# Query and key projections of an attention head as seven block products instead of eight

### What is the reference?

```python
x = x + attn(cond(x, cond_128, ...), Wq, bq, Wk, bk, Wv, bv, Wo, bo, gq, gk)

def attn(hidden, ...):                # hidden: cond mixes the 32 rows of each sequence
    q = rms_norm(hidden @ Wq + bq, gq)    # (64, 32, 512) @ (512, 4096); norm over all 4096
    k = rms_norm(hidden @ Wk + bk, gk)
    v = hidden @ Wv + bv                  # 32 heads of 128
    a = softmax(q_head @ k_head.T / sqrt(128))    # per sequence and head, 32 x 32
    return concat(a @ v_head) @ Wo + bo
```

### What does the change do?

Per head, the weights [Wq | Wk] are cut into 2 x 2 blocks (halves of the inner dimension by q, k) and the transposed hidden states into 2 x 2 blocks (halves of the inner dimension by the two chunks of rows). The product of the two is formed with seven block products of 6 matmuls (2 inner blocks x 3), in Winograd's form of Strassen's scheme. Four sums of hidden blocks (`hbt`) are formed once per half; four sums of weight blocks are formed per head on GpSimd (`adds`); ScalarE now writes the rounded part of the weights (`high`) and GpSimd the residue (`low`). VectorE and ScalarE combine the products (`s1`, `s15`, `u2`) as they leave PSUM. The larger buffers push the scores out of SBUF: each head's scores go to a DRAM scratch and are loaded again, two heads at a time, for softmax. The bias of the output rows is added in slices inside the head loop.

```diff
+    scd = nc.dram_tensor("score_scratch", (HALVES * HEADS, P, HG * SEQ), f32).ap()
...
-        hTh = sb("hTh", [P, KT, HROWS], f32r, attn)
-        hTl = sb("hTl", [P, KT, HROWS], f32r, attn)
-        sc = sb("sc", [P, HEADS * HG * SEQ], f32, attn)
+        hbm = sb("hbm", [P, 2, 4, 2, CHUNK], f32r, attn)
+        scin = sb("scin", [P, 2, 2 * HG * SEQ], f32, attn)
+        scs = [sb(f"scs{i}", [P, HG * SEQ], f32, attn) for i in range(2)]
+        raw = [sb(f"raw{i}", [P, 8, HALFK], f32, attn) for i in range(2)]
...
 sync:
+                def head_in(n, s):
+                    sp.wait_ge(s_lo, 2 * n + 2 * (base - 1))
+                    sp.dma_start(raw[s][:, 2:6, :]..., wqk[bass.ds(n, 1)]...).then_inc(s_raw[s], 16)
+                def scores_out(n, s):
+                    sp.wait_ge(s_sev, n + base + 1)
+                    sp.dma_start(scd[bass.ds(n + base, 1)]..., scs[s][:]).then_inc(s_scd[s], 16)
...
 gpsimd, in each head (before: split() of 1024 columns by two operations):
+            def adds(h, n, s):
+                r, tt = raw[s], nc.gpsimd.tensor_tensor
+                base = 4 * h * HEADS
+                pool.wait_ge(s_raw[s], 8 * n + (16 * (h * PIECES // 2 + 1) - 8 * s))
+                tt(r[:, 0, :], r[:, 3, :], r[:, 5, :], ALU.add).then_inc(s_add, 1)
+                tt(r[:, 6, :], r[:, 2, :], r[:, 3, :], ALU.subtract).then_inc(s_add, 1)
+                pool.wait_ge(s_add, 4 * n + base + 1)
+                tt(r[:, 1, :], r[:, 0, :], r[:, 2, :], ALU.subtract).then_inc(s_add, 1)
+                pool.wait_ge(s_add, 4 * n + base + 3)
+                tt(r[:, 7, :], r[:, 4, :], r[:, 1, :], ALU.subtract).then_inc(s_add, 1)
+            def low(h, n, s):
+                for part, (a, b) in enumerate(((slice(0, 3), slice(0, 3)), (slice(4, 8), slice(3, 7)))):
+                    pool.wait_ge(s_hi, 2 * n + 2 * h * HEADS + part + 1)
+                    nc.gpsimd.tensor_tensor(wset(s, 1)[:, b, :], raw[s][:, a, :], rnd(wset(s, 0)[:, b, :]),
+                                            ALU.subtract).then_inc(s_lo, 1)
+                def step(n, s):
...
+                        low(h, n + 1, 1 - s)
...
+                        adds(h, n + 2, s)
...
 tensor (before: proj() and scores()):
+            def product(bank, s, w, b, first, last):
+                for kt in range(2):
+                    c = slice(kt * HD, (kt + 1) * HD)
+                    for j, (a, m) in enumerate(((0, 0), (1, 0), (0, 1))):
+                        op = mm(ps[:, bank, :], wset(s, a)[:, w, c], b[:, m, kt, :], start=first and kt == 0 and j == 0,
+                                stop=last and kt == 1 and j == 2, skip_group_check=True)
+                return op
+            def head(h, n, s):
...
+                    pe.wait_ge(s_lo, 2 * N + 1)
...
+                    product(XB[s], s, W_A11, B[B11], True, False).then_inc(s_p[1], 1)
...
+                    pe.wait_ge(s_c22, N)
+                    product(YB[1 - s], 1 - s, W_A22, T[T4], False, True).then_inc(s_p[4], 1)
...
+                        pe.wait_ge(s_c12, N - 1)
...
+                    product(ZB[s], s, W_S1, T[T1], True, False).then_inc(s_p[5], 1)
...
+                        pe.wait_ge(s_c21, N - 1)
...
+                    product(YB[s], s, W_S2, T[T2], True, False).then_inc(s_p[6], 1)
+                    pe.wait_ge(s_lo, 2 * N + 2)
+                    pe.wait_ge(s_s1, N + 1)
+                    product(XB[s], s, W_A12, B[B21], False, True).then_inc(s_p[2], 1)
...
+                    for ready in (s_c11, s_q12, s_c22, s_c21):
+                        pe.wait_ge(ready, N)
...
+                    pe.wait_ge(s_s15, N + 1)
+                    product(ZB[s], s, W_S4, B[B22], False, True).then_inc(s_p[3], 1)
+                    pe.wait_ge(s_u2, N + 1)
...
+                    product(YB[s], s, W_S3, T[T3], False, False).then_inc(s_p[7], 1)
...
 scalar, in each head (before: four squares, four evacuations of 512 columns):
+                        fn(sq[:, 1, c1], qk[1][1 - s][:, c1], ACT.Square)
+                        act.wait_ge(s_p[1], N + 1)
+                        fn(s1[s][:], ps[:, XB[s], :], ACT.Copy).then_inc(s_s1, 1)
+                            act.wait_ge(s_add, 4 * N + 8)
+                            high(n + 1, 1 - s, 0)
+                        act.wait_ge(s_c21, N)
+                        fn(sq[:, 1, c0], qk[1][1 - s][:, c0], ACT.Square).then_inc(s_sqk, 1)
+                        high(n + 1, 1 - s, 1)
...
+                    fn(sq[:, 0, c0], ps[:, XB[s], :], ACT.Square, bias=bq)
+                    fn(qk[0][s][:, c0], ps[:, XB[s], :], ACT.Identity, bias=gb, scale=g).then_inc(s_c11, 1)
+                    act.wait_ge(s_c12, N + 1)
+                    fn(sq[:, 0, c1], qk[0][s][:, c1], ACT.Square).then_inc(s_sqq, 1)
+                    fn(qk[0][s][:, c1], qk[0][s][:, c1], ACT.Copy, scale=g).then_inc(s_q12, 1)
...
 vector, ahead of the heads of a half:
+                tt(hf[:, 0, :], hf[:, 2, :], hf[:, 0, :], ALU.subtract).then_inc(s_t, 1)
+                tt(hf[:, 2, :], hf[:, 3, :], hf[:, 2, :], ALU.subtract).then_inc(s_t, 1)
+                tt(hf[:, 3, :], hf[:, 3, :], hf[:, 0, :], ALU.subtract).then_inc(s_t, 1)
+                low(1, T1)
+                tt(hf[:, 1, :], hf[:, 1, :], hf[:, 3, :], ALU.subtract).then_inc(s_t, 1)
+                low(2, T2)
...
 vector, in each head (before: four sums of squares of 512 columns, the scores' evacuation):
+                        stt(qk[1][1 - s][:, c1], ps[:, YB[1 - s], :], bk, s15[:], ALU.add, ALU.add).then_inc(s_c22, 1)
+                            tt(acc[:, 0, :], acc[:, 0, :], sq[:, 0, :], ALU.add).then_inc(s_acq, 1)
+                        stt(qk[1][1 - s][:, c0], ps[:, YB[1 - s], :], bk, s1[1 - s][:], ALU.add, ALU.add
+                            ).then_inc(s_c21, 1)
+                        tt(s15[:], ps[:, ZB[s], :], s1[s][:], ALU.add).then_inc(s_s15, 1)
+                        tt(u2[:], ps[:, YB[s], :], s1[s][:], ALU.add).then_inc(s_u2, 1)
+                            tt(acc[:, 1, :], acc[:, 1, :], sq[:, 1, :], ALU.add).then_inc(s_ack, 1)
+                        ts(scs[1 - s][:], ps[:, S0 + 1 - s, 0:HG * SEQ], 1.0, None, ALU.mult).then_inc(s_sev, 1)
+                        bias_out(bass.ds(16 * n, SEQ))
+                        stt(qk[0][s][:, c1], ps[:, ZB[s], :], bq, u2[:], ALU.add, ALU.add).then_inc(s_c12, 1)
```

More of the change, by code:

```diff
@@ L110, in program @@
         phase = ExitStack()
+        hbt = sb("hbt", [P, 2, 4, 2, CHUNK], f32r, phase)
+        inner = ExitStack()
+        hf = sb("hf", [P, 4, 2 * CHUNK], f32, inner)
+        inner.close()
         acc = sb("acc", [P, 2, HROWS], f32, phase)
+        sq = sb("sq", [P, 2, HROWS], f32, phase)
+        s1 = [sb(f"s1{i}", [P, CHUNK], f32, phase) for i in range(2)]
+        s15 = sb("s15", [P, CHUNK], f32, phase)
+        u2 = sb("u2", [P, CHUNK], f32, phase)
         qk = [[sb(f"{n}T{i}", [P, HROWS], f32, phase) for i in range(2)] for n in "qk"]
-        sq = [sb(f"sq{i}", [P, CHUNK], f32, phase) for i in range(4)]
         phase.close()
@@ L128, in program @@
         smr = sb("smr", [P, 2 * HG], f32, phase)
+        woh = [sb(f"woh{i}", [P, PIECE], f32r, phase) for i in range(2)]
+        wol = [sb(f"wol{i}", [P, PIECE], f32r, phase) for i in range(2)]
+        xin = sb("xin", [P, HG * DM], f32, phase)
         phase.close()
@@ L177, in program @@
         s_htl = sem("s_htl")
-        s_proj = sem("s_proj")
-        s_pev = sem("s_pev")
-        s_acc = sem("s_acc")
+        s_add = sem("s_add")
+        s_hi = sem("s_hi")
+        s_lo = sem("s_lo")
+        s_hf = sem("s_hf")
+        s_t = sem("s_t")
+        s_th = sem("s_th")
+        s_tl = sem("s_tl")
+        s_p = [sem(f"s_p{i}") for i in range(8)]
+        s_s1 = sem("s_s1")
+        s_s15 = sem("s_s15")
+        s_u2 = sem("s_u2")
+        s_c11 = sem("s_c11")
+        s_c12 = sem("s_c12")
+        s_q12 = sem("s_q12")
+        s_c22 = sem("s_c22")
+        s_c21 = sem("s_c21")
+        s_sqq = sem("s_sqq")
+        s_sqk = sem("s_sqk")
+        s_acq = sem("s_acq")
+        s_ack = sem("s_ack")
+        s_scd = [sem("s_scd0"), sem("s_scd1")]
+        s_scl = [sem("s_scl0"), sem("s_scl1")]
+        s_xy = sem("s_xy")
+        s_bo = sem("s_bo")
         s_sc = sem("s_sc")
@@ L214, in program @@
         VB, Y0, S0, O0 = (0, 1, 6, 7), 2, 4, 4
+        XB, ZB, YB = (2, 1), (3, 6), (0, 7)
+        B11, B12, B21, B22 = range(4)
+        T1, T4, T3, T2 = range(4)
+        W_S1, W_S2, W_A11, W_A12, W_A22, W_S3, W_S4 = range(7)
         def rnd(t):
@@ L252, in there, with run_heads, first, done @@
             return k >= 0 and not (isinstance(i, int) and SL * i + k >= GROUPS)
+        def run_heads(eng, step):
+            for n in range(4):
+                step(n, n % 2)
+            with eng.Fori(2, HEADS // 2) as i:
+                for s in range(2):
+                    step(2 * i + s, s)
+            step(HEADS, 0)
+        def first(n, k):
+            return isinstance(n, int) and n < k
```

(230 more changed lines are left out.)

159 lines of the change are left out of this document (58 added, 101 removed).

### What does the profiler show before the change?

The page is one execution under the profiler, slowest core; times in us unless marked ns, Lnnn a source line. Parts: engine busy times, 40 slices in busy tenths (PEclk is TensorE's granted clock), DMA queues, the critical chain, the costliest instruction groups (busy, mean ns, idle before and its releaser), DMA issues.

```text
span 1760.7 us, 32542 instructions
## 1 busy us (share of the span) xinstructions
PE 1692.5 (96%) x11973; PEld 1357.5 (77%) x11980; DVE 920.4 (52%) x1632; ACT 628.4 (36%) x1356; POOL 621.4 (35%) x296
## 2 busy tenths in 40 slices
PE   5999999998999999999999999999899999999966
PEld 5888888887888888888888888887788888888611
DVE  6432332336666676666432232224766676676566
ACT  3444444443323223223444444444223323223311
POOL 3433433447322443322233433445343342242012
PEclk8999999999999999999999999999999999999988
DMA  3111111112111111102211111112111110110798
GB/s 125 39 47 48 45 39 48 48 36 84 28 33 36 48 48 36 48 13 72 85 48 48 44 39 48 48 36 72 37 49 37 48 36 26 45 48 1 181 222 224
DMA packets 37062, 102.99 MB, mean 58 GB/s; under 512 B 3728, under 2 KB 3856, under 8 KB 37008
## 3 DMA queue, kind: packets, MB, share of 16 engines
q1 hardware_dynamic: 36720, 101.20, 20.1%
q0 software_dynamic: 144, 0.79, 0.1%
q10 hardware_dynamic: 144, 0.26, 0.1%
HBM read 93.85 MB, written 8.39 MB: 58 GB/s over the span
## 4 chain that ended last, share of the span: by engine, by line
PE 91%; DVE 4%; DMA 2%; SPq 2%; issue 1%; ACT 1%; ACTq 0%; DVEq 0%
PE ps L472 40%; PE ps L585 20%; PE ps L554 19%; PE ps L569 6%; PE ps L484 2%; DMA xim<-x_scratch 2%; SPq L307 1%; PE ps L600 1%; PE ps L510 1%; DVE bdb L818 0%; DVE sma L900 0%; SPq L315 0%; DVE mean L881 0%; PE ps L537 0%; DVE sma L910 0%
## 5 line engine op out<-in xcount | busy, mean ns | idle before, releaser
L472 PE MATMUL ps<-hTh,wv 128*128 128x512 f32 x2048 | 637.7, 393 | 4.3 <-issue 4.0
L858 DVE TENSOR_TENSOR acc<-acc,sq 128x512 f32<-128x512 f32 x248 | 211.8, 854 | 498.7 <-ACT qT L679 264.4
L472 PEld LDWEIGHTS ps<-hTh,wv 128*128 128x128 f32 x2048 | 379.6, 188 | 84.8 <-issue 6.2
L472 PE MATMUL ps<-hTl,wv 128*128 128x512 f32 x1024 | 398.9, 390 | 0.0
L554 PE MATMUL ps<-wv,hTh 128*128 128x512 f32 x1024 | 362.0, 397 | 5.3 <-ACT vt L708 5.3
L360 POOL TENSOR_TENSOR wv<-raw,ones 128x1024 fp32r<-128x1024 f32 x96 | 183.4, 1910 | 486.6 <-PE ps L472 471.3
L722 ACT ACTIVATE oh<-ps,bvp 128x128 fp32r<-128x128 f32 x512 | 159.7, 363 | 500.9 <-PE ps L569 500.9
L675 ACT ACTIVATE sq<-ps,hcur 128x512 f32<-128x512 f32 x256 | 176.5, 689 | 416.1 <-PE ps L472 410.0
L940 DVE SCALAR_TENSOR_TENSOR ol<-ps,cst,oh 128x128 fp32r<-128x128 f32 x512 | 155.8, 346 | 237.1 <-ACT oh L722 236.0
L363 POOL TENSOR_TENSOR wv<-raw,wv 128x1024 fp32r<-128x1024 f32 x96 | 255.3, 2659 | 7.5
L360 POOL TENSOR_TENSOR woh<-raw,ones 128x1024 fp32r<-128x1024 f32 x32 | 62.4, 1950 | 508.3 <-PE ps L585 508.3
(11 more groups left out here) (104 smaller groups left out, 1324.7 us busy)
## 6 DMA issues: line engine op xcount, KB each, us to landing
raw<-wqk SPq DMA_DIRECT2D x64, 512.0 KB, 3.6
raw<-wvo SPq DMA_DIRECT2D x64, 512.0 KB, 3.6
xim<-x_scratch SPq DMA_DIRECT2D x64, 256.0 KB, 14.1
sc<-x SPq DMA_DIRECT2D x2, 2048.0 KB, 10.0
xg<-x_scratch SPq DMA_DIRECT2D x16, 256.0 KB, 14.5
out<-zo SPq DMA_DIRECT2D x16, 256.0 KB, 13.3
x_scratch<-yacc SPq DMA_DIRECT2D x1, 2048.0 KB, 8.4
x_scratch<-yacc SPq DMA_DIRECT2D x2, 1024.0 KB, 9.1
```

What stands on the lines that cost most here:

```text
L472: last = mm(ps[:, m, :], a[s][:, w], b[:, kt, c * CHUNK:(c + 1) * CHUNK], start=kt == 0 and j == 0, stop=kt == KT - 1 and j == 2)
L858: tt(a, a, sq[m][:], ALU.add).then_inc(s_acc, 1)
```

### What were the times without the change?

| | |
|---|---|
| median of 3 runs | 1758.73 us (1757.54 to 1763.41) |
| span of the profiled execution | 1760.7 us |
| its own device time | not listed apart from the runs above |
| busy: TensorE | 1692.5 us, 96% |
| busy: VectorE, ScalarE, GpSimd | 920.4 us, 628.4 us, 621.4 us |
| chain of waits, TensorE lines | L472 (projections) 40%, L585 20%, L554 19%, L569 6%, L484 (scores) 2% |
| 4 stages of TensorE, granted clock | 0.99 in 60 to 440 us, 1.00 to 880, 0.99 in 940 to 1300 |

### What happened to the run time?

Change in run time: -1.8%.

The kernel after takes 1729.13 us (median of 4 runs, 1726.55 to 1732.82) against 1759.78 us before: a ratio of 0.9821, 95% interval 0.9802 to 0.9839. The prediction was 1697 us, 1680 to 1740. The time fell inside the range, and the gain of 31 us is half of the 62 us forecast.

What follows compares the result with a forecast made beforehand. The prediction took TensorE to remain the limit, with other engines fitting a period of about 10.5 us. It summed 1758.7 - 87 + 25 = 1697 us, between 1680 and 1740 eight times in ten.

Steps and rivals of the forecast that it cites:

- 87 and 25: Whole kernel: 87 us saved by fewer projection matmuls over 64 heads; 25 us added by start, end and loop turns.
- TensorE sets the pace, 6 matmuls less are 1.36 us a head, 87 us in all.: Head stage: TensorE's matmuls set the period; removing 6 of 48 at 0.23 us saves 87 us over 64 heads.
- The other engines fit under a period of about 10.5 us, with the loop of GpSimd and ScalarE the nearest to it.: Per head: GpSimd 7.8 us, ScalarE about 7, VectorE 7.5 to 9; GpSimd-ScalarE mutual waits about 9.3 us, under the period.
- The strongest rival, GpSimd's small sums at 1.5 us each: Head loop: GpSimd-ScalarE loop takes 12.3 us a head, time ends near 1815 us; slower outcome given chance 0.06.
- Before the first head about 8 us of waiting per half.: Start of each half: building four input sums and evacuating each tile twice costs about 8 us of waiting.
- the double evacuation: Before each half's first head: each tile is evacuated twice, counted within the about 8 us of waiting.
- After the last head 3 us more per half.: End of each half: one product, its evacuation, square and sum follow each other, about 3 us more than before.
- The score traffic is prefetched two pairs ahead and costs nothing.: Score transfers: prefetched two pairs ahead, so they were claimed to add no time.
- Three microseconds for more loop turns.: Whole kernel: some 3 us added for more loop turns, part of the 25 us of costs.
- No other loss in the sum.: Whole kernel: the sum's 25 us held only the two new stretches per half, 22 us together, and loop turns, 3 us.

### Why was the prediction right about the saving and had under half of the losses?

The main cause of the measured outcome: one of eight block products less per head is worth 88 us on TensorE (with the eighth product put back the kernel took 1817.26 us against 1729.13), and the rest of the change costs 57 us (1817.26 against 1759.78 before). The difference is the gain of 31 us. The prediction had 87 and 25. That the time still lay in its range is owed to the width of the range, and not to the sum of the losses.

- *TensorE sets the pace, 6 matmuls less are 1.36 us a head, 87 us in all.* Right. TensorE was busy for all of 276 us in the middle of the head stage, and the product put back cost 88.1 us. (6 x 0.23 is 1.38 and not 1.36, 88 us in all; the slip is 1 us.)
- *The other engines fit under a period of about 10.5 us, with the loop of GpSimd and ScalarE the nearest to it.* Right. The period is 10.64 us, with GpSimd busy 8.2 us of it (7.8 forecast), VectorE 7.9 (7.5 to 9), ScalarE 6.1 (7). The strongest rival, GpSimd's small sums at 1.5 us each, did not hold the period: the four took 1.72, 0.83, 0.74 and 0.75 us, 4.0 in all where 3 were forecast. The 0.14 us above the forecast are 9 us over 64 heads, and some 10 us went when the four sums of hidden blocks were left out and the plain blocks taken in their place, for a reason that stayed open.
- *Before the first head about 8 us of waiting per half.* About right. Leaving out the four sums of hidden blocks gave 27.8 us, of which some 17 lie at the two starts, 8.5 each. But the forecast counted only waiting and the double evacuation. In the trace the 6.7 us wait in the first half is followed by 12 matmuls that take 5.3 us at a granted clock of 0.50, the lower level of 1.2 GHz, where 2.8 is usual (4.3 us in the second half). The Trainium skill, TensorE: Matmul & The Clock Gate, section Part 1, states two levels of the array's clock, 1.2 GHz after idle time and 2.4 GHz when busy; the trace agrees: the two waits for the sums and the two for the v weights all had matmuls at 0.50 behind them.
- *After the last head 3 us more per half.* Right as a length, but too dear in the sum: from the end of the unbroken run of products to the end of the sums of squares it is 9.0 us against 6.1, but 1.7 us of it are the late product, one of the seven of the last head, whose work was in the sum already. By these rows the loss is 1.2 us a half, not 3.
- *The score traffic is prefetched two pairs ahead and costs nothing.* This step failed. No wait for a load of scores shows among TensorE's, but the stores stand in the one queue of SyncE ahead of the loads of v weights, and the last store waits for the last head. So the weights came late, and TensorE stood still for 13.0 and 10.9 us before stage two. With the loads moved ahead of the stores the kernel took 1720.01 us: about 9 us were the net price, known to some 5 us. The rest of the 24 us had hidden the first softmax, which then became the wait instead.
- *Three microseconds for more loop turns.* None was seen; every head in the middle of the stage takes the same 10.64 us. The kernel before had 12 short stops of TensorE, 4.0 us in all, one every fourth head, and these are gone.
- *No other loss in the sum.* This step failed too. VectorE's work for the second half's hidden states now collides with heads 1 to 3 of the first half. TensorE's waits for k in the whole run are 6.6 us, 4.8 of them at that place, and with the slower matmuls behind them these three heads take 39.0 us, where the same heads of the second half take 31.9: some 7 us. Before the change VectorE did that work without a wait of TensorE's there.

With both the loads first and the sums left out the kernel took 1691.83 us, 37 us under the kernel after, the sum of the two single gains. That leaves about 20 us of the 57 that no run isolated. In that kernel the collision in heads 1 to 3 takes some 8 of them, by the comparison of the two halves; the drain and the first softmax, now uncovered, are the candidates that the traces show for the rest.

### What carries over to other kernels?

Where an engine has no idle time in steady state, work taken from it can pay in full (88 us here), and doing that work twice is a good way to prove it; look for the losses at the two ends of the stage, where the pipeline that was added fills and drains. When a change adds transfers to a queue, follow that queue's program in order up to the next stage's first load: a store that waits for the last result holds back every load behind it. A long wait in a trace is not its own price, since removing it uncovers whatever it lay over (24 us of wait, about 9 us of gain). Where two halves of a kernel run the same code and one has extra work, the difference between them prices that work without another run.

### What did the runs show of the hardware?

A sum of two SBUF tiles on VectorE took twice its time beside a GpSimd operation, and GpSimd's next operation paid in turn. Timeline of the kernel after:

```profile
212.57 2.40 POOL L478 TENSOR_TENSOR wv<-raw,wv 128x1024 fp32r<-128x1024 f32 x1 [0.56 <-ACT wv L807]
...
213.54 2.51 DVE L1082 TENSOR_TENSOR acc<-acc,sq 128x1024 f32<-128x1024 f32 x1
...
214.93 1.72 POOL L467 TENSOR_TENSOR raw<-raw 128x256 f32<-128x256 f32 x1
```

Alone the VectorE sum takes 1.21 us. Here it ends at 216.05, 1.08 us after GpSimd's operation ended at 214.97, and GpSimd's sum of 256 columns, 0.73 us alone, ends at 216.65, 0.60 us after VectorE's. Both rests are 0.13 us under the times alone, so the numbers look like taking turns, not like sharing. The Trainium skill, SBUF — State Buffer, section Who interferes with whom, states that a VectorE instruction with two inputs in SBUF contends with a GpSimd instruction that reads SBUF, that their shared port pair is an exclusive lock, and that the order of issue decides who waits; the trace agrees. Here it cost nothing on the path, as TensorE had no idle time in that stretch.
